# A transformer block with routed experts: second expert layers and the shared expert in fp32 instead of split fp16

### Which function is being tuned?

```python
x = x + 0.5 * ffn(layernorm(x))
x = x + attention(layernorm(x))
x = x + 0.5 * ffn(layernorm(x))

def _ffn(x, w1, b1, w2, b2):                   # 128 -> 512 -> 128
    h = jax.nn.gelu(x @ w1.T + b1)
    return h @ w2.T + b2

def ffn(xf):                                   # xf: 2048 x 128
    routing = softmax(xf @ router_w.T + router_b)
    sel_w, sel_idx = top_k(routing, 2)         # 2 of 8 experts
    sel_w = sel_w / sel_w.sum(axis=-1, keepdims=True)
    comb = zeros_like(routing).at[arange(U)[:, None], sel_idx].set(sel_w)
    acc = _ffn(xf, shared_w1, shared_b1, shared_w2, shared_b2)
    for e in range(8):
        acc = acc + comb[:, e, None] * _ffn(xf, w1[e], b1[e], w2[e], b2[e])
    return acc
```

### What does the change do?

The second layers of the experts and both layers of the shared expert are multiplied in fp32. The gathered rows are stored and transposed in fp32 and split into halves after the transpose; the routed experts' first layer stays in split fp16. The shared expert's order on TensorE, the order of the weight loads and of the weight splitting change with it, and the ring of GELU outputs grows from 6 to 12.

```diff
-    POOL_UNITS = 6
-    HB, HID, H32, XG, XT, YS = 3, 8, 6, 24, 3, 4
-    POOL_W2 = (4, 5, 6, 7)
+    HB, H32, XG, XT, YS = 3, 12, 24, 3, 4
+    POOL_W1 = (4, 5, 6, 7)
...
-    xs = [nc.dram_tensor(f"xs{f}", (NT * P, 2 * D), f16, kind="Internal").ap() for f in range(2)]
+    xs = [nc.dram_tensor(f"xs{f}", (NT * P, D), f32, kind="Internal").ap() for f in range(2)]
...
             def ffn(f):                                              # GpSimd
-                for b in range(NBLK):
-                    low_rows(f, b)
-                for u in range(4):
-                    low_unit(f, u)
+                if f == 0:
+                    for i, e in enumerate(POOL_W1):
+                        pool.wait_ge(w1_up, i + 1)
+                        w = slice(e * F, (e + 1) * F)
+                        nc.gpsimd.tensor_tensor(w1l[:, w], stage[:, w], w1h[:, w], ALU.subtract).then_inc(w1_pool, 1)
                 pool.wait_ge(slot_ready, f + 1)
                 for t in range(NT - POOL_SLOTS, NT):
                     last = nc.gpsimd.tensor_scalar(in_slot[f][1][:, t, :], slot_no[:, :],
                                                    coordf[:, 1, NT + t:NT + t + 1], None, ALU.is_equal)
                 last.then_inc(in_slot_pool, 1)
-                for u in range(4, POOL_UNITS):
-                    low_unit(f, u)
...
                 for u in range(UNITS):                               # ScalarE
-                    if u == SHARED:
-                        hi(f, u - 1)
-                    gelu(f, u)
-                    if u > 0 and u != SHARED:
-                        hi(f, u - 1)
...
-                    if f == 0 and u < SHARED:
-                        (split_hi1, split_hi2)[u % 2](u // 2)
+                    gelu(f, u)
+                    if f == 0 and u < SHARED and u % 2 == 1:
+                        split_w1(u // 2)
...
             def take_tile(f, s):                                     # VectorE
                 dve.wait_ge(xt_psum, tile_done(f, s))
                 n = tile_done(f, s) - 1
-                nc.vector.tensor_copy(xt[n % XT], T_BANK[n % 2][:, 0:P].bitcast(f16)).then_inc(xt_ready, 1)
+                high, low = xt[n % XT][:, 0:P], xt[n % XT][:, P:2 * P]
+                nc.vector.tensor_copy(high, T_BANK[n % 2][:, 0:P]).then_inc(xt_high, 1)
+                dve.wait_ge(xt_high, n + 1)
+                nc.vector.tensor_tensor(low, T_BANK[n % 2][:, 0:P], high, ALU.subtract).then_inc(xt_ready, 1)
...
             def up_shared(f, u):                                     # TensorE
-                nc.tensor.matmul(dst, w1h[:, w], xh[:, tok], start=True, stop=False)
-                nc.tensor.matmul(dst, w1h[:, w], xl[:, tok], start=False, stop=False)
-                nc.tensor.matmul(dst, w1l[:, w], xh[:, tok], start=False, stop=True).then_inc(h_psum, 1)
+                nc.tensor.matmul(H_BANK[n % HB][:, :], w1[:, j * P:(j + 1) * P], xT[b],
+                                 start=True, stop=True).then_inc(h_psum, 1)
...
             def turn(f, s):
-                dst = T_BANK[n % 2][:, 0:P].bitcast(f16)
-                nc.tensor.transpose(dst[:, 0:P], xg[s % XG][:, 0:D], identh[:, :])
-                nc.tensor.transpose(dst[:, P:2 * P], xg[s % XG][:, D:2 * D], identh[:, :]).then_inc(xt_psum, 1)
+                nc.tensor.transpose(T_BANK[n % 2][:, 0:P], xg[s % XG], identf[:, :]).then_inc(xt_psum, 1)
...
             def down_tile(f, s, e):
-                wait_lo(pe, n)
+                pe.wait_ge(h32_ready, n + 1)
                 pe.wait_ge(y_read, g - 1)
...
-                        nc.tensor.matmul(y, hidh[i][:, tok], w2h[:, w], start=False, stop=False)
-                        nc.tensor.matmul(y, hidl[i][:, tok], w2h[:, w], start=False, stop=False)
-                        last = nc.tensor.matmul(y, hidh[i][:, tok], w2l[:, w], start=False, stop=(k == FC - 1))
+                        last = nc.tensor.matmul(y, h32[n % H32][:, k * P:(k + 1) * P], w2[:, bass.ds(e * F + k * D, D)],
+                                                start=False, stop=(k == FC - 1))
...
             def ffn(f):                                              # TensorE, after the router
+                up_block(0)
+                ranks(f)
+                if f == 0:
+                    pe.wait_ge(brow_in, 6 * 16)
+                down_block(0)
+                up_block(1)
+                down_block(1)
+                up_block(2)
+                up_block(3)
+                tables(f)
                 pe.wait_ge(te_ready, f + 1)
...
+                down_block(2)
+                turn(f, 0)
+                turn(f, 1)
+                down_block(3)
```

More of the change, by code:

```diff
@@ L111, in macaron_block_kernel @@
         half = sb("half", [P, NT], i32)
[L113 to L116, removed]
+        w1 = sb("w1", [P, F])
+        w1h = sb("w1h", [P, NR * F], f16)
+        w1l = sb("w1l", [P, NR * F], f16)
+        w2 = sb("w2", [P, NEX * FC * D])
         b1 = sb("b1", [P, FC])
@@ L193, in macaron_block_kernel @@
         hpT = [sb(f"hpT{i}", [P, BLK]) for i in range(2)]
-        stage = probs[0][:, :].bitcast(f32)[:, 0:NEX * F]
-        stage2 = probs[1][:, :].bitcast(f32)[:, 0:NEX * FC * D]
         big = [t[:, :].bitcast(f32) for t in probs]
+        stage = big[1][:, 0:NR * F]
         v32f = [t[:, :, :].rearrange("p t e -> p (t e)") for t in v32]
         hpf = [t[:, :, :].rearrange("p t e -> p (t e)") for t in hpair]
[L201 to L205, removed]
+        xT = [big[0][:, b * BLK:(b + 1) * BLK] for b in range(NBLK)]
         in_slot = [[t.bitcast(f16).rearrange("p (t s) -> p t s", s=P) for t in hpf],
@@ L215, in macaron_block_kernel @@
         YG = (2, NBLK)
[L216 to L221, removed]
+        h32 = [t[:, :] for t in p32] + [qsks[:, i * S:(i + 1) * S].bitcast(f32) for i in range(H32 - NRING)]
+        xg = [t[:, i * 2 * D:(i + 1) * 2 * D].bitcast(f32) for t in (hh[0], hh[1], hpT[0][:, :].bitcast(f16),
+                                                                     hpT[1][:, :].bitcast(f16), vls[:, 0:4 * 2 * D],
+                                                                     vls[:, 4 * 2 * D:]) for i in range(4)]
         ysb = [v32f[0][:, i * D:(i + 1) * D] for i in range(YS)]
@@ L238, in macaron_block_kernel @@
         x_in = [sem(f"x_in{g}") for g in range(NBLK)]
-        w1_in = [sem(f"w1_in{e}") for e in range(NEX)]
-        w2_in = [sem(f"w2_in{e}") for e in range(NEX)]
+        shared_in, w2_in = sem("shared_in"), sem("w2_in")
+        w1_in = [sem(f"w1_in{e}") for e in range(NR)]
         rw_in, b1_in, bsrc_in, brow_in, wa_in, wo_in, out_done = (sem(n) for n in
@@ L245, in macaron_block_kernel @@
             ("const_ready", "const1_ready", "const2_ready", "bpart_ready"))
-        w1_hi, w2_hi, w2_up, w1_lo, w2_lo, w2_pool, wa_hi, wa_lo = (sem(n) for n in
-            ("w1_hi", "w2_hi", "w2_up", "w1_lo", "w2_lo", "w2_pool", "wa_hi", "wa_lo"))
+        w1_hi, w1_up, w1_lo, w1_pool, wa_hi, wa_lo = (sem(n) for n in
+            ("w1_hi", "w1_up", "w1_lo", "w1_pool", "wa_hi", "wa_lo"))
         dve_step = sem("dve_step")
-        pre_xn, pre_xa, pre_T, pre_xT, pre_xh, pre_xl = (sem(n) for n in
-            ("pre_xn", "pre_xa", "pre_T", "pre_xT", "pre_xh", "pre_xl"))
+        pre_xn, pre_xa, pre_T, pre_xT = (sem(n) for n in ("pre_xn", "pre_xa", "pre_T", "pre_xT"))
         pre_stat, post_stat, y_stat = sem("pre_stat"), sem("post_stat"), sem("y_stat")
-        xrow_hi, xrow_lo, xs_in = sem("xrow_hi"), sem("xrow_lo"), sem("xs_in")
+        xs_in = sem("xs_in")
         lg_psum, both_ready, rank_psum, slot_ready, same_tile, in_tile_ready, in_slot_dve, in_slot_pool, table_psum, te_ready, \
@@ L260, in macaron_block_kernel @@
         yg_in = [sem(f"yg_in{i}") for i in range(NBLK)]
-        xt_psum, xt_ready = sem("xt_psum"), sem("xt_ready")
-        h_psum, h32_ready, hidh_ready, lo_pool, lo_dve, y_psum, y_read = (sem(n) for n in
-            ("h_psum", "h32_ready", "hidh_ready", "lo_pool", "lo_dve", "y_psum", "y_read"))
+        xt_psum, xt_high, xt_ready = sem("xt_psum"), sem("xt_high"), sem("xt_ready")
+        h_psum, h32_ready, y_psum, y_read = (sem(n) for n in ("h_psum", "h32_ready", "y_psum", "y_read"))
         first_added, second_scaled, combined = sem("first_added"), sem("second_scaled"), sem("combined")
@@ L379, in tokens, with weights1, weights2 @@
                 sp.dma_start(res[:, TB * g:TB * (g + 1), :], x[:, TB * g:TB * (g + 1), :]).then_inc(x_in[g], 16)
[L381 to L384, removed]
+            def weights1(e):
+                sp.dma_start(stage[:, e * F:(e + 1) * F], w1e[:, e]).then_inc(w1_in[e], 16)
+            def weights2(e, src, ready):
+                sp.dma_start(w2[:, e * F:(e + 1) * F], src.rearrange("p c d -> p (c d)")).then_inc(ready, 16)
             for g in range(NBLK):
@@ L388, in _ @@
             sp.dma_start(rb_sb[:, :], rb.partition_broadcast(P)).then_inc(rw_in, 16)
-            weights(NR)
+            sp.dma_start(w1[:, :], w1s).then_inc(shared_in, 16)
```

(153 more changed lines are left out.)

38 lines of the change are left out of this document (2 added, 36 removed).

### What does the profiler show before the change?

One profiled execution on the slowest core, in us unless ns is written; L12 is line 12 of the kernel. 1 busy time (PEld: TensorE's weight loads), 2 busy tenths in 40 slices (PEclk: granted clock), 3 DMA queues, 4 the chain that ended last, 5 costly groups with the idle time before them and its releaser, 6 DMA issues.

```text
span 940.3 us, 28600 instructions
## 1 busy us (share of the span) xinstructions
PE 757.0 (81%) x9146; PEld 521.3 (55%) x9146; DVE 690.5 (73%) x1632; ACT 593.9 (63%) x1314; POOL 509.7 (54%) x679
## 2 busy tenths in 40 slices
PE   2867999923689999999999999999987087899980
PEld 2545666611245666757667576675765054666660
DVE  6864444336799999999999999999965965343443
ACT  3743444423288898888888888898884364334342
POOL 4682777432055655555556565465562447177753
PEclk9877999965799999999999999999999557999996
DMA  8112111031332231321312313223100010011114
GB/s 276 47 31 73 47 50 51 27 104 29 73 69 51 55 68 34 67 60 41 67 36 65 67 34 67 50 52 69 36 2 2 0 46 26 7 50 49 50 39 142
DMA packets 35608, 51.96 MB, mean 55 GB/s; under 512 B 8461, under 2 KB 16909, under 8 KB 35533
## 3 DMA queue, kind: packets, MB, share of 16 engines
q1 hardware_dynamic: 30540, 40.71, 17.5%
q0 software_dynamic: 4992, 10.23, 3.7%
HBM read 17.33 MB, written 8.26 MB: 27 GB/s over the span
## 4 chain that ended last, share of the span: by engine, by line
PE 44%; DVE 32%; issue 12%; ACT 4%; DMA 3%; DVEq 1%; POOL 1%; SPq 1%; POOLq 0%; ACTq 0%
DVE mpart L1084 8%; DVE probs L1093 6%; PE bank L1269 4%; PE bank L1255 3%; PE bank L1252 3%; PE bank L1421 3%; DVE ll L1041 3%; PE bank L1381 3%; PE bank L1370 2%; PE bank L1371 2%; PE bank L1271 2%; DVE qsks L948 2%; PE bank L1257 2%; PE bank L1256 2%; PE bank L1270 2%
## 5 line engine op out<-in xcount | busy, mean ns | idle before, releaser
L1084 DVE TENSOR_REDUCE mpart<-bank 128x1 f32<-128x512 f32 (+3 forms) x384 | 206.8, 547 | 12.6 <-PE bank L1385 5.4
L781 ACT CAST probs<-p 128x512 f16<-128x512 f32 (+3 forms) x384 | 195.8, 510 | 19.6 <-POOL p L603 17.0
L595 POOL TENSOR_TENSOR probs<-p,probs 128x512 f16<-128x512 f32 (+2 forms) x128 | 134.9, 1054 | 131.6 <-ACT probs L781 131.2
L768 ACT ACTIVATE p<-bank 128x512 f32<-128x512 f32 (+3 forms) x384 | 189.2, 493 | 22.7 <-PE bank L1371 18.8
L1093 DVE TENSOR_TENSOR probs<-p,probs 128x512 f16<-128x512 f32 (+3 forms) x256 | 188.2, 735 | 12.5 <-ACT probs L781 12.5
L948 DVE TENSOR_TENSOR qsks<-p,qsks 128x512 f16<-128x512 f32 x98 | 70.3, 723 | 121.1 <-ACT qsks L694 120.8
L1452 PE MATMUL bank<-vh,probs 128*128 128x65 f16 x1152 | 144.6, 195 | 0.0
L1453 PE MATMUL bank<-vls,probs 128*128 128x64 f16 x1152 | 144.5, 192 | 0.0
L1454 PE MATMUL bank<-vh,probs 128*128 128x65 f16 x1152 | 144.1, 193 | 0.0
L1381 PE MATMUL bank<-qsks 128*128 128x512 f16 (+3 forms) x384 | 128.1, 336 | 19.2 <-DVE mpart L1084 15.2
L686 ACT ACTIVATE p<-bank 128x512 f32<-128x512 f32 x78 | 46.6, 597 | 136.7 <-PE bank L1257 135.0
(11 more groups left out here) (217 smaller groups left out, 2020.7 us busy)
## 6 DMA issues: line engine op xcount, KB each, us to landing
qsks<-hh SPq DMA_DIRECT2D x96, 128.0 KB, 2.4
qms<-hh SPq DMA_DIRECT2D x32, 128.0 KB, 2.4
qsks<-ll SPq DMA_DIRECT2D x32, 128.0 KB, 2.3
km<-ll SPq DMA_DIRECT2D x32, 128.0 KB, 2.4
probs<-w1e SPq DMA_DIRECT2D x8, 256.0 KB, 6.6
probs<-w2e SPq DMA_DIRECT2D x8, 256.0 KB, 6.8
hpair<-ye SPq DMA_DIRECT2D x4, 512.0 KB, 3.8
probs<-ye SPq DMA_DIRECT2D x4, 512.0 KB, 5.6
```

The lines of the kernel that those rows point to most:

```text
L595: nc.gpsimd.tensor_tensor(pl[c % 2][:, POFF[k]:POFF[k] + n], p32[k % NRING][:, 0:n], ph[c % 2][:, POFF[k]:POFF[k] + n], ALU.subtract).then ...
L768: nc.scalar.activation(p32[k % NRING][:, 0:n], S_BANK[k % 2][:, 0:n], ACT.Exp, scale=SCALE).then_inc(exp_done, 1)
L781: nc.scalar.copy(ph[c1 % 2][:, POFF[k1]:POFF[k1] + n], p32[k1 % NRING][:, 0:n]).then_inc(ph_ready, 1)
L1084: nc.vector.tensor_reduce(mpart[:, i, k0 // 512:k0 // 512 + 1], A_BANK[k % 2][:, 0:n], AX.X, ALU.max).then_inc(max_done, 1)
```

### How long did it take before?

| | us |
|---|---|
| time before, median of 3 runs (942.21 to 943.56) | 942.49 |
| the profiled execution, its span | 942.12, 940.3 |
| TensorE busy (9146 instructions) | 757.0 (81%) |
| VectorE busy | 690.5 (73%) |
| ScalarE busy | 593.9 (63%) |
| GpSimd busy | 509.7 (54%) |
| split of GELU's output, low half on VectorE (L948), x98, mean 0.723 | 70.3 |
| high half on ScalarE (L694), x110, mean 0.611 | 66.9 |
| GpSimd's comparisons in the second layer (L551), x7, mean 1.336 | 9.2 |

### Faster or slower?

Run time stayed within half a per cent, down by 0.32%.

The changed kernel takes 939.08 us (median of 20 runs, 936.13 to 941.62) against 942.1 us for the kernel before in the same sessions (939.83 to 944.89): a ratio of 0.9968, 95% interval 0.9959 to 0.9977. It is 3 us faster, where 11 were forecast. The profiled execution took 939.56 us, span 937.8.

The account below looks back on a forecast made before the run. TensorE was taken to bound the tiles, and its waits and low clock the part before them. Loop ends 2, tiles 5 and the second layer's earlier start 4 sum to 11 us: predicted 931 us, range 919 to 946.

Parts of the forecast that it names:

- The change acts in the two expert layers, not in attention.: Whole kernel: the change was placed in the two expert layers; attention had no term in the 11 us.
- TensorE sets the pace of a tile, and only it: Tile part, second expert layer: TensorE busy 100.78 of 110 us; ScalarE's cast and VectorE's subtraction don't set the pace.
- Four fp32 matmuls for twelve in fp16, 0.07 us less per tile: Tiles: 1.14 us with issue gap against 0.89 us in fp32; 0.07 us off each of 78 tiles, 5 us.
- The fp32 transpose: Tiles, gathered rows: transposing in fp32 was to give back about 0.1 us of the saving.
- About 2 us for the delay of the cast and the subtraction at the two ends of the tiles: Tile loop's two ends: only the delay of ScalarE's cast and VectorE's subtraction goes, about 2 us in all.
- GpSimd's 2.64 us for a scatter and a gather as a floor of a tile: Tiles: GpSimd needs 2.64 us for a scatter and a gather, so a tile can't fall far below that.
- The shared expert, costlier in fp32 but without waits: Before the tiles: costlier fp32 matmul, but TensorE runs on and holds its clock; second layer's tiles start about 4 us earlier.
- GpSimd's comparisons: First expert layer: seven at 1.3 us each, behind weight splitting; TensorE idles before the table matmuls, nothing counted as gained.
- The way to the other side, fp32 at the low clock and 956 us: Low clock, gap not hidden: shared parts lose 4 us each, tiles 0.1 us each; 956 us; chance of slower 0.22.

### Why was the prediction right or wrong?

The direction was right and the time lay in the range, but by luck: the gain in the expert layers was three times the 11 us forecast, and a loss that the sum did not have took nine tenths of it back.

**The main cause of the small result.** The change made the two expert layers 34.3 us faster (the first from 211.0 to 194.9 us, the second from 217.3 to 199.1), and attention, which it doesn't touch, 31.8 us slower (512.0 to 543.8). Attention is a loop of six iterations. By shortening the code ahead of it, the change moved the loop on the grid of blocks in which the engines fetch their code, so that TensorE and ScalarE fetched the loop's code anew in each iteration: 18 and 10 fetches in two iterations, none before. At the five jumps back TensorE stood still for 19.5 us in all, up to 4.2 us each, with nothing to wait for, and behind one of them it ran at a granted clock of 0.59 for some us; the iteration grew from 58.0 to 62.6 to 64.5 us. With 204 empty instructions on TensorE (100 at its start, 104 behind the first layer) and 124 on ScalarE, which put both loops back on the old grid, the changed kernel took 911.09 us, attention 513.6. In the other direction, 52 empty instructions at TensorE's start made the kernel before take 970.07 us, and 4 at ScalarE's start 953.96 us, against 941.8 and 941.5. Two places of each loop were tried, no others.

**"The change acts in the two expert layers, not in attention."** This is the step that failed: attention stood at nothing in the sum and cost 31.8 us. It is true of the work and false of the time: the place of an untouched loop in the instruction stream is part of what a change changes. The profile before showed the fetches in its queue rows (49 and 27), but nothing in it showed how near the loop was to losing its place.

**TensorE sets the pace of a tile, and only it.** Right: the cast on ScalarE and the subtraction on VectorE went, and the tiles became shorter by what TensorE saved. In the changed kernel TensorE is busy 95.00 of 95 us there.

**Four fp32 matmuls for twelve in fp16, 0.07 us less per tile.** Mis-sized. A tile went from 2.73 to 2.45 us on average, four times the term: from the first tile's bias matmul to the last's it is 90.7 us instead of 101.2 to 101.3 in each expert layer, 21 us in all instead of 5. The four fp32 matmuls were priced at 0.89 us, as in attention; here they take 1.09 us up to the next tile's bias matmul, where the twelve in fp16 took 1.21 on average. That saves 0.12 us. The fp32 transpose was expected to give back 0.1 us and saved 0.04, and a tile's twelve fp16 matmuls by the experts' first weights, which the change leaves as they are, take 0.68 us instead of 0.81, for which the sum had nothing. Before, TensorE stopped at a tile's first bias matmul without waiting for another engine (4.5 us in 22 tiles); after, it doesn't. TensorE's program for a tile's second layer went from 9 register instructions to 5 and from twelve weight loads to eight, so the engine's sequencer may keep further ahead. That this and not something else closed the gaps is read from the two traces and wasn't tried by itself.

**About 2 us for the delay of the cast and the subtraction at the two ends of the tiles.** About right: from the last tile's bias matmul to the end of its layer it is 0.8 us less in each expert layer. With that the gain of the expert layers adds up: 11.6 us ahead of the tiles, 21.1 in them, 1.6 behind them, 34.3 in all.

**GpSimd's 2.64 us for a scatter and a gather as a floor of a tile.** Wrong as it was used. A scatter and a gather take 2.57 us after (849.69 to 852.26), more than the tile's 2.45; but 13 gathers in the first expert layer and 9 in the second are done before the first scatter, and the last tiles need no gather, so GpSimd may fall behind a little in each tile without setting the pace.

**The shared expert, costlier in fp32 but without waits.** Right in kind, too small in size. TensorE no longer waited for halves, and its mean granted clock from the router to the tiles rose from 0.75 to 0.90. In the second expert layer the tiles started 6.9 us earlier after the router, where 4 were forecast. For the first expert layer nothing was counted, since GpSimd's comparisons were expected to delay the table matmuls. TensorE did wait for them, 7.6 us, but they took 0.6 us each. The 1.3 us at which they were priced was a mean: in the kernel before three of the seven took 1.5 to 3.6 us and four took 0.6. The first layer's tiles started 5.1 us earlier behind the router too (53.9 us instead of 59.0).

**The way to the other side, fp32 at the low clock and 956 us.** Didn't happen: the part with the shared expert had a mean granted clock of 0.90 in fp32 and 0.75 before, and the tiles had 1.00.

### What carries over to other kernels?

Compare the stages that a change does not touch before explaining those that it does; here they hid over nine tenths of the gain. Where a program has a hardware loop, read the code fetches in the DMA queue rows inside the loop, and TensorE's "issue" at the jump back: if they come in every iteration, moving the loop by some instructions on that engine, or a shorter body, may be worth more than the edit under study. Put such fillers where the engine is idle, since they cost time as well (each took TensorE 0.15 us, and 204 of them held up its start by 14 us).

### What did the runs show of the hardware?

- Code is fetched in blocks of 16 KB for TensorE (88 fetches, 1.44 MB) and of 8 KB on the queue on which ScalarE's fetches appear (49 fetches, 0.40 MB). The Trainium skill, "Runtime: NRT & Kernel Launch", section "Instruction fetch mechanics", states an instruction memory filled in blocks of 16 KiB, 128 KiB of it for TensorE and 32 KiB for most other engines; the blocks agree for TensorE and not for the other queue, where the measurement decides.
- The same section of the Trainium skill says that a taken branch whose target isn't in the window of two pages forces a fetch before execution goes on. The stop of 4.16 us with the fetches beside it agrees. The two pages don't: the kernel before jumped back over 1782 instructions, seven pages, five times, and its 49 fetches in the whole profile are its program once through.
- How much of a loop is kept, and where the limit lies, stays open. A loop that was fetched anew cost TensorE nine blocks per jump back (44 or 45 more in the profile, over five jumps) and ScalarE five (24 or 25 more). A rule that would give these numbers: the loop is kept while the blocks that it touches, and one more fetched ahead, fit the memory, an estimated eight blocks on TensorE and four on ScalarE (128 and 32 KiB by the same section of the Trainium skill, divided by the blocks measured). But counted from the first instruction of the compiled programs, TensorE's loop touches eight blocks in the kernel before, where it was kept, and seven in the changed one, where it was not, and ScalarE's touches three in both. The rule comes out only if 43 to 53 more instructions stood ahead of TensorE's program and 53 to 56 ahead of ScalarE's; then the loops touch seven and eight blocks, three and four. ScalarE's fetches speak for such an offset: in the changed kernel they come about 56 and 176 records behind a jump back, where the count has the borders at 99 and 227. TensorE's fetch times don't decide it, and no run measured the offset or the limit.
- The two stops don't add up. TensorE's alone cost 29.9 us of attention (the kernel before with 52 fillers), ScalarE's alone 13.0 (with 4), both together 31.8 (the changed kernel).
- Four fp32 matmuls of 128x128 by 128 columns run as eight steps whose starts are 0.11 us apart, in attention and in the tiles alike. They take 0.89 us in attention and 1.09 us in a tile, where the first step lasts 0.21 us and another 0.21 us pass between the last step and the bias matmul behind it.
- An empty instruction that counts up a semaphore takes TensorE 0.15 us: 204 of them one behind the other took 31 us.
